# Small vectors as rows turned on TensorE, x in quarters, epsilon on VectorE and the last bias in pieces

## The chip, the cores and the metric

The kernel runs on one core of a Trainium2 chip. The metric is device time in microseconds, the median of several runs; lower is better. All times below are microseconds unless they are marked ns.

## What is computed

Two blocks in a row over x of 2 batch elements x 1024 tokens x 256, in float32, both steered by one vector cond of 256 per batch element.

```python
# block 0: a transformer block with modulated norms, 16 heads of 64, MLP of 1024
mod = silu(c) @ W_mod + b_mod
sh_msa, sc_msa, g_msa, sh_mlp, sc_mlp, g_mlp = split(mod, 6)
x = x + g_msa * attention(modulate(layernorm(x), sh_msa, sc_msa), W_qkv, W_out, b_out)
x = x + g_mlp * ff(modulate(layernorm(x), sh_mlp, sc_mlp), W1, b1, W2, b2)
# block 1: linear attention with softmax over head columns (q) and over tokens (k)
xn = layer_norm(x, norm_g, norm_b)
q, k, v = softmax(xn @ Wq + bq), softmax over tokens(xn @ Wk + bk), xn @ Wv + bv
y = q @ (k^T v) per head of 16
scale, shift = split(silu(emb) @ emb_W + emb_b, 2)
h = silu(layer_norm(y, sn_g, sn_b) * (1 + scale) + shift) @ out_W + out_b
out = x + cond * h
```

## The kernel before, in words

Tokens lie on the 128 partitions, eight tiles of 256 columns for each batch element (`xs`). Products in float32 accuracy are made of three products of rounded parts (a lead and a rest: `xnh` and `xnl`, `wh` and `wl`). The order of every engine is written out by hand, one block of code an engine, with semaphores between them; there is no planner. Each engine takes its instructions strictly in that order, so an instruction that waits holds all behind it on the same engine. The work in order:

**Start, for batch element 0.** The SP queue loads x in two halves, the first weights, then W_mod, emb_W and sixteen constants. ScalarE's queue loads `cT` (cond in columns), a third of W_mod and `cols` (b_mod in columns) (L1078 to L1080). A vector "in columns" means that its element j*128+p goes to partition p, column j: a transfer of 4-byte pieces. ScalarE makes silu(cond) (L1082). TensorE waits for it and for W_mod and `cols`, then makes four modulation columns (L1296, matmuls with 2 columns), transposes the normalised x (`layer_norm` of TensorE, L1317), makes four more columns, and goes through the list PROLOGUE: projections of q and k (L1338), score maxima (L1366), projections of v (L1346), with the eight gate products (L1303) and the embedding columns between them. VectorE beside it takes the statistics of both halves of x (L696, L708), scales both (L718), makes the affine columns from the modulation (L669 to L674), the rests `xnl` (L802), and the reductions of the score maxima. ScalarE applies the affine columns on the way out of the transposes (L1097, L1100).

**Norm chain.** For every half (4 tiles) of a norm VectorE takes the statistics `mv`; GpSimd adds epsilon (`veps`, L503) and raises to the power -1/2 (`rstd`, L505); VectorE scales (L718); TensorE transposes (L1317); ScalarE writes the result (L1097, L1100).

**Attention, two times eight pairs of heads.** TensorE's scores, maxima, sums and products with v, ScalarE's exponentials, GpSimd's additions, VectorE's maxima. It is most of the span.

**Output product, MLP, block 1.** These have weights with their rests, and residual additions on VectorE (L727) out of the four banks `y_ps`. The bias times its gate (`gbias`, made by GpSimd at L646) is added to all of `xs` by VectorE, `add_bias`, L820. For the last product (k = 2) this addition stands between the statistics of the first half of Y and its scaling:

```python
                    statistics(b, 3, h)
                    if h == 0:
                        add_bias(b, 2, slice(0, TT))
                    scale_rows(b, 3, h, Y)
                dve.wait_ge(bias_done, 3 * b + 3)
                for t in range(TT):
                    residual(b, 16, t)
```

**End of a batch element on the other engines.** ScalarE copies Y out of PSUM (L1281), loads a function table for SiLU and applies it to the transposed rows (L1100, with the table load under the same line). TensorE waits for the last copy of Y (`ya_done`) and the scaled rows, transposes the first half (L1317); for the first batch element a values projection of the next follows (L1346, twelve matmuls); three tiles of the last product (L1430), the transposes of the second half, five tiles more. SP stores `xs` in two halves.

Of the kernel before, what the change touches and what calls it, by code (L numbers as in the profile page):

```python
# [15 lines left out]
F32 = mybir.dt.float32  # L16
F32R = mybir.dt.float32r
ACT = mybir.ActivationFunctionType
ALU = mybir.AluOpType
# [19 lines left out]

ST_CREDIT = STEPS + 1  # L40
# [152 lines left out]
def dit_kernel(nc, x, cond, W_mod, b_mod, W_qkv, W_out, b_out, W1, b1, W2, b2,  # L193
               norm_g, norm_b, Wq, bq, Wk, bk, Wv, bv, emb_W, emb_b, sn_g, sn_b, out_W, out_b, out):
    with ExitStack() as ctx:
# [24 lines left out]
        b1c = sb("b1c", [P, MB])  # L220
        bkc = sb("bkc", [P, KD])
# [85 lines left out]
        cT = at("cT", [P, B, KD], F32, k1 + 16384)  # L307
        sc = at("sc", [P, B, KD], F32, k1 + 16384 + 32)
        cols = at("cols", [P, 16], F32, k1 + 16384 + 64)
        mc = at("mc", [P, 16, B], F32, k1 + 16384 + 128)  # L310
        lnp = at("lnp", [P, 4, KD], F32, k1 + 16384 + 256)
# [11 lines left out]
        def lnT_ps(b, k, h, j):  # L323
# [6 lines left out]
        cond_ld, early_ld, cols_ld, emb_ld, const_ld = (  # L330
            sem("cond_ld"), sem("early_ld"), sem("cols_ld"), sem("emb_ld"), sem("const_ld"))
# [24 lines left out]
        gbias_done, bias_done = sem("gbias_done"), sem("bias_done")  # L356
# [32 lines left out]
        def _(sp):  # L389

            for h in range(2):
                sp.dma_start(xs[:, h * 4:h * 4 + 4, :], x_v[0, :, h * 4:h * 4 + 4, :]).then_inc(x_ld[h], 16)
# [16 lines left out]
            load_w(0, 0)  # L409
            load_wv(0, 0)  # L410
            n = 0
            with nc.allow_non_contiguous_dma(reason="small vectors into columns"):
                sp.dma_start(Wm[:, :, 3 * D:5 * D], W_mod.rearrange(rows, p=P)[:, :, 3 * D:5 * D]).then_inc(cols_ld, 16)
                sp.dma_start(We[:, :, :], emb_W.rearrange(rows, p=P)).then_inc(emb_ld, 16)
                for dst, src in [(Wm[:, :, 2 * D:3 * D], W_mod.rearrange(rows, p=P)[:, :, 2 * D:3 * D]),
                                 (Wm[:, :, 5 * D:6 * D], W_mod.rearrange(rows, p=P)[:, :, 5 * D:6 * D]),
                                 (cols[:, 12:16], emb_b.rearrange("(j p) -> p j", p=P)),
                                 (gb[:, 0, :], b_mod[2 * D:3 * D].partition_broadcast(P)),
                                 (gb[:, 1, :], b_mod[5 * D:6 * D].partition_broadcast(P)),
                                 (b1c[:, :], b1.rearrange("(j p) -> p j", p=P)),  # L420
                                 (bkc[:, :], bk.rearrange("(j p) -> p j", p=P))] \
                        + [(lnp[:, n, :], v.rearrange("(j p) -> p j", p=P))
                           for n, v in enumerate((norm_g, norm_b, sn_g, sn_b))] \
                        + [(gates[:, b, 2, :], cond[b, :].partition_broadcast(P)) for b in range(B)] \
                        + [(rowbias[:, n, :], v.partition_broadcast(P)) for n, v in enumerate((b_out, b2, out_b))]:
                    sp.dma_start(dst, src).then_inc(const_ld, 16)
                    n += 1
# [53 lines left out]
        def _(pool):  # L481
# [109 lines left out]
            for b in range(B):  # L591
# [52 lines left out]
                for k in (1, 2):  # L644
                    pool.wait_ge(bias_done, 3 * b + k)
# [10 lines left out]
        def _(dve):  # L656
# [25 lines left out]
            def embedding_columns():  # L682
                dve.wait_ge(modps, 2)
                dve.wait_ge(const_ld, 16 * N_CONST_DMAS)
                for b in range(B):
                    v.tensor_tensor(mc[:, 12:16, b], ps[:, 4, 8:16].rearrange("p (j b) -> p j b", b=B)[:, :, b],
                                    cols[:, 12:16], ALU.add).then_inc(mod_step, 1)
# [129 lines left out]
            def add_bias(b, k, hs):  # L817
# [3 lines left out]
                if hs.stop == TT:  # L821
                    i.then_inc(bias_done, 1)
# [875 lines left out]
```

## Time and profile before

| | us |
|---|---|
| median of 3 runs | 1122.8 |
| lowest and highest run | 1117.0, 1122.97 |
| the profiled execution, its own time | 1122.88 |
| its span in the profile | 1121.2 |
| TensorE busy | 1081.1 |
| VectorE, ScalarE, GpSimd busy | 728.1, 732.3, 679.3 |

The span is what the profiler saw from the first instruction to the last; the execution's own time has 1.7 more around it. Times in timelines count from the start of the span. A row of a timeline gives the start, the length of a group, the engine, the line and the operation, how many instructions it merges, and in brackets how long the engine was idle before it and what ended that. Matmuls overlap, so the length of one is more than the distance to the next. PE is TensorE's matmul, PEld its weight load, DVE is VectorE, ACT is ScalarE, POOL is GpSimd; a q behind a name is the engine's queue, where it issues DMAs.

### The profile page before, as it was taken

To read this page: it belongs to the slowest core of one execution; us is meant where nothing else is said; L and a number is where in the kernel's file an instruction comes from. 1 tells how busy PE (TensorE), PEld (TensorE's weight loads), DVE (VectorE), ACT (ScalarE), POOL (GpSimd) and SP (SyncE) were. 2 spreads that over 40 slices of the span, in tenths; PEclk is the share of its full clock that TensorE was granted. 3 is DMA by queue.
4 is the path that set the end of the run, shared out by engine and by line. 5 is a ranking of instruction groups with operands and counts; after the bars stand their busy time and mean duration, and the time that the engine had idled before them with its cause. 6 is when DMAs were issued, how large, how long until landed. Compare 5 with 4: busy or idle time off the path is not lost. (4 is left out here: it accounts for less than half of the span.)

```text
span 1121.2 us, 17684 instructions
## 1 busy us (share of the span) xinstructions
PE 1081.1 (96%) x6816; PEld 710.3 (63%) x6816; DVE 728.1 (65%) x1106; ACT 732.3 (65%) x864; POOL 679.3 (61%) x379
## 2 busy tenths in 40 slices
PE   4999999999999998999999999999999999999996
PEld 4656555656556654788786566565556565458985
DVE  4656566556656668876884556565666666777675
ACT  2266777777777778484255777777777777856343
POOL 2069787979787979000113977977979797801001
PEclk9999999999999999999999999999999999999998
DMA  6000100000000010201002010000000000020100
GB/s 164 20 1 10 39 20 1 11 10 11 10 1 10 11 48 1 86 1 48 1 1 85 10 38 11 11 10 1 20 9 3 11 1 1 1 85 1 39 1 38
DMA packets 27364, 24.63 MB, mean 22 GB/s; under 512 B 6416, under 2 KB 24720, under 8 KB 27280
## 3 DMA queue, kind: packets, MB, share of 16 engines
q1 hardware_dynamic: 24928, 22.95, 6.7%
q8 instruction: 55, 0.90, 0.3%
q10 hardware_dynamic: 2352, 0.53, 0.2%
q14 instruction: 29, 0.24, 0.1%
HBM read 21.38 MB, written 2.10 MB: 21 GB/s over the span
## 5 line engine op out<-in xcount | busy, mean ns | idle before, releaser
L778 DVE TENSOR_REDUCE mpart<-ps 128x1 f32<-128x512 f32 x512 | 329.2, 685 | 206.2 <-PE ps L1366 205.5
L636 POOL TENSOR_TENSOR acc<-acc,pb 128x1024 f32<-128x1024 f32 x176 | 431.2, 2450 | 42.0 <-ACT pb L1186 22.9
L1186 ACT ACTIVATE pb<-ps 128x1024 f32<-128x1024 f32 x256 | 258.5, 1022 | 143.8 <-PE ps L1396 143.0
L1417 PE MATMUL ps<-pb,vn 128*64 128x512 f32 x1024 | 247.5, 605 | 0.9 <-ACT o_raw L1160 0.9
L1146 ACT COPY ps<-mb 128x1024 f32<-128x1024 f32 x222 | 225.8, 1017 | 18.1 <-ACT pb L1186 0.7
L1366 PE MATMUL ps<-pt 64*128 64x512 f32 x1536 | 233.1, 408 | 4.4 <-DVE mpart L778 3.8
L1366 PEld LDWEIGHTS ps<-pt 64*128 64x128 f32 x1536 | 133.6, 184 | 124.0 <-issue 86.6
L1396 PE MATMUL ps<-pt 64*128 64x512 f32 x1536 | 200.1, 391 | 3.8 <-ACT ps L1146 3.3
L1396 PEld LDWEIGHTS ps<-pt 64*128 64x128 f32 x1536 | 142.8, 184 | 46.6 <-ACT ps L1146 11.2
L503 POOL TENSOR_SCALAR veps<-mv 128x4 f32<-128x4 f32 x16 | 8.8, 549 | 210.8 <-DVE mv L708 210.7
L1417 PEld LDWEIGHTS ps<-pb,vn 128*64 128x64 f32 x1024 | 62.4, 136 | 114.2 <-issue 83.0
L765 DVE TENSOR_TENSOR pt<-ps,pt 128x512 fp32r<-128x512 f32 x64 | 44.2, 691 | 84.7 <-ACT pt L1112 84.7
L636 POOL TENSOR_TENSOR acc<-pb 128x1024 f32<-128x1024 f32 x30 | 71.6, 2386 | 43.2 <-ACT pb L1186 43.2
L743 DVE RECIPROCAL rec<-sums 128x256 f32<-128x256 f32 x52 | 90.6, 1742 | 0.0
L565 POOL TENSOR_TENSOR OT<-o_raw,rec 128x512 f32<-128x512 f32 x26 | 33.5, 1290 | 64.7 <-DVE rec L743 64.7
L1338 PE MATMUL ps<-xnh,wh 128*128 128x512 f32 x128 | 57.3, 448 | 0.0
L1097 ACT ACTIVATE xTh<-ps,affs 128x512 fp32r<-128x512 f32 x16 | 12.6, 787 | 62.2 <-PE ps L1317 62.2
L1338 PE MATMUL ps<-xnh,wl 128*128 128x512 f32 x128 | 51.5, 403 | 0.0
L1338 PE MATMUL ps<-xnl,wh 128*128 128x512 f32 x128 | 51.1, 399 | 0.0
L1140 ACT COPY mb<-ps 128x1024 f32<-128x1024 f32 x32 | 32.5, 1016 | 22.0 <-PE ps L1382 22.0
L1112 ACT CAST pt<-ps 128x512 fp32r<-128x512 f32 x64 | 37.2, 582 | 9.9 <-PE ps L1338 9.6
L1346 PE MATMUL ps<-wvh,xnh 128*128 128x256 f32 x128 | 39.6, 309 | 0.0
(161 smaller groups left out, 1641.0 us busy)
## 6 DMA issues: line engine op xcount, KB each, us to landing
wraw<-in_L_cond_W_qkv_dram SPq DMA_DIRECT2D x32, 128.0 KB, 2.3
xs<-in_x_dram SPq DMA_DIRECT2D x4, 512.0 KB, 4.6
wvraw<-in_L_cond_W_qkv_dram SPq DMA_DIRECT2D x16, 128.0 KB, 2.2
Wof<-in_L_cond_W_out_dram SPq DMA_DIRECT2D x2, 1024.0 KB, 5.4
W1s<-in_L_cond_W_dram SPq DMA_DIRECT2D x2, 1024.0 KB, 4.8
W2s<-in_L_cond_W_dram SPq DMA_DIRECT2D x2, 1024.0 KB, 7.1
out_dram<-xs SPq DMA_DIRECT2D x4, 512.0 KB, 2.7
x_next<-in_x_dram SPq DMA_DIRECT2D x2, 512.0 KB, 4.9
```

Source lines behind the costliest of these rows:

```text
L636: g_.tensor_tensor(acc[:, c, :, :], other, pb[:, s % 4, :, :], ALU.add).then_inc(presum_done, 1)
L743: i = v.reciprocal(rec[:, cs], sums[:, cs])
L765: v.tensor_tensor(dst[:, cs], ring[bank], lead[:, cs].bitcast(F32), ALU.subtract).then_inc(ring_free[bank], 1)
L778: v.tensor_reduce(mpart[:, h * TPC + t, kc:kc + 1], ring[bank], AX.X, ALU.max).then_inc(ring_free[bank], 1)
L1112: a.copy(lead[:, cs], ring[bank]).then_inc(lead_done, 1)
L1146: a.copy(st[S % 2], mb[:, :, :]).then_inc(fill_done, 1)
L1186: a.activation(pb[:, s % 4, :, :], st[s % 2], ACT.Exp, scale=DH ** -0.5).then_inc(exp_done, 1)
L1338: last = mm(ring[bank], w[:, kin, i % 2, :], xx[:, kin, cs], start=(n == 0), stop=(n == 5))
L1346: last = mm(ring[bank][:, t * 2 * P:(t + 1) * 2 * P], xx[:, kin, ts], w[:, kin, :], start=(n == 0), stop=(n == 5))
L1366: i = mm(ring[banks[h]], q[par][hs, qs], k[par][hs, ks], start=(q is qh and k is kh), stop=q is ql)
L1396: i = mm(st[s % 2][:, h, :], k[hs, ks], q[hs, qs], start=False, stop=q is ql[par], skip_group_check=True)
L1417: i = mm(o_ps[h * DH:(h + 1) * DH, :], vn[p // 2 % 2][:, t, p % 2 * P + h * DH:p % 2 * P + (h + 1) * DH], pb[:, s % 4, h, :], start=(t == ...
```

## The change

1. cond and b_mod are loaded as rows of 128 (`vecs1`, 4 and 12 rows) on ScalarE's queue ahead of W_mod; TensorE transposes them into PSUM, VectorE copies them to `cols1`. ScalarE's silu and VectorE's first affine columns wait for the copy.
2. emb_b, b1, bk, norm_g, norm_b, sn_g, sn_b are loaded as rows (`vecs2`, 22 in all) on SP's queue, transposed in one go ahead of ("v", 1) in the PROLOGUE and copied with the embedding columns.
3. TensorE transposes the identity into an unused bank 6 times before it waits for the first rows and 20 times behind their transpose.
4. x of batch element 0 comes in four DMAs for two; VectorE waits for each; the scaling of the first half stands before the statistics of the second.
5. On SP's queue the second part of W_mod goes ahead of the first value weights, emb_W behind them.
6. The epsilon goes from GpSimd to VectorE, for all sixteen halves of norms.
7. The last bias is added in four pieces of two tiles: one between the two `cm` products, one behind the scaling of the first half, two between residual additions.

```diff
+WARM = (6, 20)
...
             for h in range(2):
-                sp.dma_start(xs[:, h * 4:h * 4 + 4, :], x_v[0, :, h * 4:h * 4 + 4, :]).then_inc(x_ld[h], 16)
+                sp.dma_start(xs[:, h * 4:h * 4 + 2, :], x_v[0, :, h * 4:h * 4 + 2, :]).then_inc(xq_ld[h], 16)
+                sp.dma_start(xs[:, h * 4 + 2:h * 4 + 4, :], x_v[0, :, h * 4 + 2:h * 4 + 4, :]).then_inc(x_ld[h], 16)
...
             load_w(0, 0)
+            sp.dma_start(Wm[:, :, 3 * D:5 * D], W_mod.rearrange(rows, p=P)[:, :, 3 * D:5 * D]).then_inc(cols_ld, 16)
             load_wv(0, 0)
+            sp.dma_start(We[:, :, :], emb_W.rearrange(rows, p=P)).then_inc(emb_ld, 16)
+            r = 0
+            for src in (emb_b, b1, bk, norm_g, norm_b, sn_g, sn_b):
+                rs = slice(r, r + src.shape[0] // P)
+                sp.dma_start(vecs2[rs, :], src.rearrange("(j p) -> j p", p=P)).then_inc(vec_ld[1], 16)
+                r = rs.stop
...
-                    pool.wait_ge(mv_done, n + 1)
-                    g_.tensor_scalar(veps[:, hs], mv[:, hs, 1], EPS, 1.0, ALU.add, ALU.mult).then_inc(veps_done, 1)
                     pool.wait_ge(veps_done, n + 1)
                     g_.tensor_tensor(rstd[:, hs], veps[:, hs], nhalf[:, :], ALU.pow).then_inc(rstd_done, 1)
...
             def embedding_columns():
+                dve.wait_ge(vecT_full[1], 1)
                 dve.wait_ge(modps, 2)
-                dve.wait_ge(const_ld, 16 * N_CONST_DMAS)
+                v.tensor_copy(cols2[:, :], ps[:, 4, 16:38]).then_inc(vec_done[1], 1)
+                dve.wait_ge(vec_done[1], 1)
...
                 i.then_inc(mv_done, 1)
+                dve.wait_ge(mv_done, n + 1)
+                hs = slice(h * 4, h * 4 + 4)
+                v.tensor_scalar(veps[:, hs], mv[:, hs, 1], EPS, 1.0, ALU.add, ALU.mult).then_inc(veps_done, 1)
...
+            dve.wait_ge(vecT_full[0], 1)
+            v.tensor_copy(cols1[:, :], ps[:, 7, 0:16]).then_inc(vec_done[0], 1)
             for h in range(2):
-                dve.wait_ge(x_ld[h], 16)
-                statistics(0, 0, h, xs)
-            for h in range(2):
+                for t in range(h * 4, h * 4 + 4):
+                    if t % 2 == 0:
+                        dve.wait_ge((xq_ld if t % 4 == 0 else x_ld)[h], 16)
+                    tile_statistics(xs, t)
+                statistics(0, 0, h)
                 scale_rows(0, 0, h, xs)
+            dve.wait_ge(vec_done[0], 1)
             first_modulation()
...
                 for h in range(KD):
+                    if h == 1:
+                        add_bias(b, 2, slice(0, 2))
                     dve.wait_ge(ctx_full, b * 2 + h + 1)
...
                     statistics(b, 3, h)
+                    scale_rows(b, 3, h, Y)
                     if h == 0:
-                        add_bias(b, 2, slice(0, TT))
-                    scale_rows(b, 3, h, Y)
-                dve.wait_ge(bias_done, 3 * b + 3)
+                        add_bias(b, 2, slice(2, 4))
                 for t in range(TT):
+                    if t % 2 == 0:
+                        dve.wait_ge(bias_part, b * 4 + t // 2 + 1)
                     residual(b, 16, t)
+                    if t in (1, 2):
+                        add_bias(b, 2, slice(2 * t + 2, 2 * t + 4))
...
-                act.dma_start(cT[:, :, :], cond.rearrange("b (k p) -> p b k", p=P)).then_inc(cond_ld, 16)
-                act.dma_start(Wm[:, :, 0:2 * D], W_mod.rearrange(rows, p=P)[:, :, 0:2 * D]).then_inc(early_ld, 16)
-                act.dma_start(cols[:, 0:12], b_mod.rearrange("(j p) -> p j", p=P)).then_inc(early_ld, 16)
-            act.wait_ge(cond_ld, 16)
+            act.dma_start(vecs1[0:4, :], cond.rearrange("b (k p) -> (b k) p", p=P)).then_inc(vec_ld[0], 16)
+            act.dma_start(vecs1[4:16, :], b_mod.rearrange("(j p) -> j p", p=P)).then_inc(vec_ld[0], 16)
+            act.dma_start(Wm[:, :, 0:2 * D], W_mod.rearrange(rows, p=P)[:, :, 0:2 * D]).then_inc(early_ld, 16)
+            act.wait_ge(vec_done[0], 1)
...
             pe.wait_ge(consts, 1)
+            for n in range(WARM[0]):
+                nc.tensor.transpose(ps[:, 6, n % TPC * P:(n % TPC + 1) * P], ident[:, :], ident[:, :])
+            pe.wait_ge(vec_ld[0], 32)
+            nc.tensor.transpose(ps[:, 7, 0:16], vecs1[0:16, :], ident[0:16, 0:16]).then_inc(vecT_full[0], 1)
+            for n in range(WARM[1]):
+                nc.tensor.transpose(ps[:, 6, n % TPC * P:(n % TPC + 1) * P], ident[:, :], ident[:, :])
             pe.wait_ge(silu_done, 1)
-            pe.wait_ge(early_ld, 32)
+            pe.wait_ge(early_ld, 16)
...
+                    pe.wait_ge(vec_ld[1], 7 * 16)
+                    nc.tensor.transpose(ps[:, 4, 16:38], vecs2[0:22, :], ident[0:22, 0:22]).then_inc(vecT_full[1], 1)
...
-N_CONST_DMAS = 16
+N_CONST_DMAS = 9
```

## Rows read from the trace of the kernel before

**Rows 1.** The page: busy time of TensorE, share of the span, instructions.
```profile
PE 1081.1 (96%) x6816; PEld 710.3 (63%) x6816; DVE 728.1 (65%) x1106; ACT 732.3 (65%) x864; POOL 679.3 (61%) x379
```
**Rows 2.** Timeline of the start: start, length, engine, line, operation, count, idle before.
```profile
5.18 1.41 DVE L696 BATCH_NORM_STATS2 stat<-xs 128x6 f32<-128x256 f32 x4 [5.18 <-DMA xs<-in_x_dram]
7.18 0.19 POOL L503 TENSOR_SCALAR veps<-mv 128x4 f32<-128x4 f32 x1 [4.68 <-DVE mv L708]
7.38 1.41 DVE L696 BATCH_NORM_STATS2 stat<-xs 128x6 f32<-128x256 f32 x4 [0.38 <-DMA xs<-in_x_dram]
...
10.79 2.60 DVE L718 TENSOR_SCALAR xh_next<-xs,mv,rstd 128x256 f32<-128x256 f32 x4 [0.33 <-POOL rstd L505]
14.51 3.55 PE L1296 MATMUL ps<-sc,Wm 128*128 128x2 f32 x16 [14.51 <-DMA cols<-in_L_cond_b_mod_dram]
17.92 3.65 PE L1317 MATMUL ps<-ident,xh_next 128*128 128x128 f32 x16
...
19.11 0.78 ACT L1097 ACTIVATE xnh<-ps,affs 128x512 fp32r<-128x512 f32 x1 [13.56 <-PE ps L1317]
...
21.36 3.41 PE L1296 MATMUL ps<-sc,Wm 128*128 128x2 f32 x16
24.60 1.03 DVE L802 TENSOR_TENSOR xnl<-xn,xnh 128x512 fp32r<-128x512 f32 x1 [0.64 <-ACT xn L1100]
24.64 0.77 PE L1338 MATMUL ps<-xnh,wh 128*128 128x512 f32 x1
...
29.48 0.62 PE L1338 MATMUL ps<-xnh,wl 128*128 128x512 f32 x1
...
31.08 0.39 PE L1338 MATMUL ps<-xnh,wl 128*128 128x512 f32 x1
```
**Rows 3.** DMA issues: target and source, queue, count, KB each, us to landing.
```profile
Wm<-in_L_cond_W_mod_dram ACTq DMA_DIRECT2D x1, 512.0 KB, 7.6
...
cT<-in_cond_dram ACTq DMA_DIRECT2D x1, 2.0 KB, 4.5
cols<-in_L_cond_b_mod_dram ACTq DMA_DIRECT2D x1, 6.0 KB, 12.5
...
lnp<-in_L_cond_norm_g_dram SPq DMA_DIRECT2D x1, 1.0 KB, 2.2
```
**Rows 4.** Timeline of the end of the second batch element.
```profile
1093.82 0.35 DVE L1058 SCALAR_TENSOR_TENSOR cm<-ps,small,blockdiag 128x128 f32<-128x128 f32 x1 [0.96 <-PE ps L1639]
1098.93 2.26 DVE L820 TENSOR_TENSOR xs<-xs,gbias 128x2048 f32<-128x2048 f32 x1
1099.10 2.14 POOL L503 TENSOR_SCALAR veps<-mv 128x4 f32<-128x4 f32 x1 [26.65 <-DVE mv L708]
1101.27 0.82 ACT L1281 COPY Y<-ps 128x256 f32<-128x256 f32 x2 [0.35 <-PE ps L1653]
1102.11 1.28 ACT L1100 ACT_TABLE_LOAD   x1
1102.44 1.38 DVE L718 TENSOR_SCALAR xh<-Y,mv,rstd 128x256 f32<-128x256 f32 x4 [1.25 <-POOL rstd L505]
1104.08 1.06 PE L1317 MATMUL ps<-ident,xh 128*128 128x128 f32 x8 [2.40 <-DVE xh L718]
1104.74 1.45 ACT L1100 ACTIVATE xT<-ps,affs 128x512 f32<-128x512 f32 x2 [1.35 <-PE ps L1317]
1106.24 5.49 PE L1430 MATMUL ps<-oW,xT 128*128 128x256 f32 x12 [1.10 <-ACT xT L1100]
```
**Rows 5.** Timeline of the end of the first batch element.
```profile
584.19 0.82 ACT L1281 COPY Y<-ps 128x256 f32<-128x256 f32 x2 [0.53 <-PE ps L1653]
586.32 1.93 PE L1317 MATMUL ps<-ident,xh 128*128 128x128 f32 x8 [1.72 <-DVE xh L718]
...
590.24 2.75 PE L1430 MATMUL ps<-oW,xT 128*128 128x256 f32 x12
```
**Rows 6.** Windows in the last product: length, busy of five engines, PEclk, DMA, GB/s.
```profile
1109.00:1110.00 1.00, 1.00 (x4) 0.82 (x3) 0.00 (x0) 0.00 (x0) 0.00 (x0) 0.50 0.00 0
```

More of the change, by code:

```diff
@@ L219, in dit_kernel @@
         gbias = sb("gbias", [P, 1, D])
-        b1c = sb("b1c", [P, MB])
-        bkc = sb("bkc", [P, KD])
+        cols2 = sb("cols2", [P, 22])
+        b1c, bkc = cols2[:, 4:12], cols2[:, 12:14]
+        lnp = cols2[:, 14:22].rearrange("p (n k) -> p n k", n=4)
         nhalf = sb("nhalf", [P, TPC])
@@ L327, in dit_kernel @@
         qv_ps = [ps[:, t if t < 4 else 4 + t % 2, :] for t in range(TT)]
-        cond_ld, early_ld, cols_ld, emb_ld, const_ld = (
-            sem("cond_ld"), sem("early_ld"), sem("cols_ld"), sem("emb_ld"), sem("const_ld"))
+        early_ld, cols_ld, emb_ld, const_ld = sem("early_ld"), sem("cols_ld"), sem("emb_ld"), sem("const_ld")
+        vec_ld, vecT_full, vec_done = (
+            [sem("vec_ld0"), sem("vec_ld1")], [sem("vecT_full0"), sem("vecT_full1")], [sem("vec_done0"), sem("vec_done1")])
+        xq_ld = [sem("xq_ld0"), sem("xq_ld1")]
         tick = sem("tick")
@@ L409, in _ @@
             load_w(0, 0)
+            sp.dma_start(Wm[:, :, 3 * D:5 * D], W_mod.rearrange(rows, p=P)[:, :, 3 * D:5 * D]).then_inc(cols_ld, 16)
             load_wv(0, 0)
-            n = 0
[L412 to L427, printed above, removed]
@@ new lines, in _ @@
+            sp.dma_start(We[:, :, :], emb_W.rearrange(rows, p=P)).then_inc(emb_ld, 16)
[4 more added lines that the diff above has]
+                r = rs.stop
+            n = 0
+            for dst, src in [(Wm[:, :, 2 * D:3 * D], W_mod.rearrange(rows, p=P)[:, :, 2 * D:3 * D]),
+                             (Wm[:, :, 5 * D:6 * D], W_mod.rearrange(rows, p=P)[:, :, 5 * D:6 * D]),
+                             (gb[:, 0, :], b_mod[2 * D:3 * D].partition_broadcast(P)),
+                             (gb[:, 1, :], b_mod[5 * D:6 * D].partition_broadcast(P))] \
+                    + [(gates[:, b, 2, :], cond[b, :].partition_broadcast(P)) for b in range(B)] \
+                    + [(rowbias[:, n, :], v.partition_broadcast(P)) for n, v in enumerate((b_out, b2, out_b))]:
+                sp.dma_start(dst, src).then_inc(const_ld, 16)
+                n += 1
@@ L820, in add_bias @@
                 i = v.tensor_tensor(xs[:, hs, :], xs[:, hs, :], gbias[:, :, :].to_broadcast([P, hs.stop - hs.start, D]), ALU.add)
-                if hs.stop == TT:
+                if k == 2:
+                    i.then_inc(bias_part, 1)
+                elif hs.stop == TT:
                     i.then_inc(bias_done, 1)
@@ L1076, in _ @@
             a = nc.scalar
-            with nc.allow_non_contiguous_dma(reason="small vectors into columns"):
-                act.dma_start(cT[:, :, :], cond.rearrange("b (k p) -> p b k", p=P)).then_inc(cond_ld, 16)
-                act.dma_start(Wm[:, :, 0:2 * D], W_mod.rearrange(rows, p=P)[:, :, 0:2 * D]).then_inc(early_ld, 16)
-                act.dma_start(cols[:, 0:12], b_mod.rearrange("(j p) -> p j", p=P)).then_inc(early_ld, 16)
-            act.wait_ge(cond_ld, 16)
+            act.dma_start(vecs1[0:4, :], cond.rearrange("b (k p) -> (b k) p", p=P)).then_inc(vec_ld[0], 16)
+            act.dma_start(vecs1[4:16, :], b_mod.rearrange("(j p) -> j p", p=P)).then_inc(vec_ld[0], 16)
+            act.dma_start(Wm[:, :, 0:2 * D], W_mod.rearrange(rows, p=P)[:, :, 0:2 * D]).then_inc(early_ld, 16)
+            act.wait_ge(vec_done[0], 1)
             a.activation(sc[:, :, :], cT[:, :, :], ACT.Silu).then_inc(silu_done, 1)
```

17 lines of the change are left out of this document (9 added, 8 removed).

## The prediction

> **What bounds it now.** The first view is the page's busy time [rows 1]: TensorE is busy for 96% of the span, so what leaves another engine saves nothing unless TensorE stood waiting for it or ran at half clock. The change touches three stretches where one of these holds; the attention between them keeps its instructions, and I cost it at nothing.
>
> The second view is the timeline of the start [rows 2]. TensorE does nothing until 14.51, and what releases it is a DMA, the b_mod columns. The view of DMAs [rows 3] says why: 6 KB took 12.5 us to land, behind and beside 512 KB of W_mod that took 7.6. From 14.51 TensorE is then the chain itself: 3.55 of modulation, 3.65 of transposes, 3.41 of modulation, projections from 24.64. Durations tell its clock: a projection's matmul lasts 0.62 still at 29.48 and 0.39 at 31.08, so all up to then ran at the lower of the two levels (1.2 GHz) and what follows at 2.4. The x tiles were normalised by 13.39 (10.79 + 2.60) and waited.
>
> The third view is the end of each batch element, in the timelines of the second [rows 4] and the first [rows 5]. VectorE adds the bias to all eight tiles from 1098.93 for 2.26, and GpSimd's epsilon, 128x4, takes 2.14 beside it; elsewhere it takes 0.19 [rows 2]. Behind it stand the power on GpSimd, the scaling (1102.44), the transposes (1104.08 after 2.40 idle), ScalarE's SiLU (1104.74), the product (1106.24). In that product three tiles took 5.49, where the first batch element's took 2.75 [rows 5]: the granted clock reads 0.50 there [rows 6].
>
> **The change, part by part. Columns by rows.** Two small DMAs go out first on ScalarE's queue, 4 and 12 rows of 512 bytes; W_mod is third there, at about 1.7 instead of 1.27. It landed at 8.9 (1.27 + 7.6 [rows 3]), so I put it at 9.3, and TensorE can begin 5.2 earlier. The first column load took 4.5 on this queue, the norm vectors, alone, 2.2, the b_mod columns 12.5 [rows 3]: the ends for a row load. The nearest row is the cond load, same queue and moment, but in 512 pieces where now 4 go: I take 3.5, so both have landed by 4.8. A transpose (0.23, 3.65 / 16) and a copy of 0.2 put VectorE free at about 5.3. New is that VectorE waits here with everything else queued behind it. Its first statistics began at 5.18 when x came, so this costs 0.1; at 4.5 a load it costs 1.1, at 12.5 some 9 (rival C).
>
> **x in quarters, and the order on VectorE.** The SP queue issues four loads for two, some 0.9 more ahead of the weights, whose first reader on GpSimd comes after both powers; SP's other DMAs stay sixteen in number after W_mod, emb_W and the weights, with seven rows for seven columns. Two quarters make the old half, so x is there at about the same time. But the scaling of the first half now stands before the statistics of the second. From statistics to scaling takes 3.41 (7.38 to 10.79 [rows 2]), a scaling 1.38 alone [rows 4] and 2.60 beside GpSimd's weight split. After: 5.2 + 3.41 + 1.38 + 3.41 + 2.60 = 16.0, where it was 13.39. So the DMA goes from the path and VectorE's chain takes its place. If two tiles are done before the second quarter lands it ends 0.7 sooner, and 1.2 sooner if the weight split misses it.
>
> **The start.** TensorE does the four modulation columns (9.3 to 12.9) and the first half's transposes (to 14.7) ahead of that. From 16.0: half of 3.65 for the second half's transposes, 3.41 for the next columns, so projections at 21.3 instead of 24.64. ScalarE starts at about 16.7 (some 0.7 for the affine columns that VectorE makes after its scaling). From its start to the last of the four differences xnl were 6.5 (19.11 to 25.63); the first two, which the first projection wants, take half of that and are there at 20. The gain is **3.3**, by ends 2.2 (columns at 4.5 a load) and 5.2 (16.0 less 0.7 and 1.2). All other work of the opening hangs on these projections and moves along. The 26 turns of the identity cost nothing: at 0.23 they are 6 us of an idle 14.5. Were the vectors so late that the 20 ended after 11, they would delay the modulation. The remaining transpose (0.23), its wait and a 0.2 copy come long after the seven rows have landed: nothing.
>
> **Epsilon on VectorE.** Sixteen instructions of 0.19 move and one more wait with them. Twelve or more stand where TensorE is busy: nothing. At the two ends, the change of place of the bias does the work: from 1099.10, where GpSimd's began, scaling can start at 1102.44 - (2.14 - 0.19) = 1100.49 and ends by 1101.9.
>
> **What is late next.** The transposes also wait for the last copy of Y, which begins the row at 1101.27, two of 0.82 together, so 1102.1; the SiLU waits for its table, 1102.11 + 1.28 = 1103.4. Instead of 1104.74 it starts there: **1.3** in the second batch element. In the first, Y ends at 585.0 [rows 5] where the transposes began at 586.32, and these ran at the lower level (1.93 for eight against 1.06 [rows 4]). With 0.5 of idle time where 1.72 stood the clock should hold; then the twelve value matmuls behind the transposes are done beside ScalarE, whose table (1.28) and two SiLUs (1.45 [rows 4]) end at 587.8, and the product begins at 588.0 instead of 590.24: **2.2**. If the clock falls all the same, it is the 1.2 by which the transposes come sooner.
>
> In the second the idle time ahead of the product goes from 3.5 to some 2.2, and the nearest row is the first batch element's: idle 1.72, clock down, and up again before 590.24. So I let it fall, but come back after half the stretch that the 5.49 show: of 2.74 (5.49 - 2.75) lost, 1.2 come back. Ends: nothing and all 2.7. Second batch element: **2.5**.
>
> **Bias in pieces.** Each piece is a quarter of 2.26, 0.57. The first lies in a wait of 0.96 on VectorE [rows 4]. The second is behind the scaling, ahead of the second half's statistics: these end at about 1107, before the three products (1105.0 + 2.8 at best) let the transposes ask for them. The last two stand between the residual additions, where a product comes each 0.92 (2.75 / 3) into one of four banks: covered, and if not, at most 1.1.
>
> **Sum.** 3.3 + 2.2 + 2.5 = 8.0. The profiled execution took 1122.88 (span 1121.2, 1.7 around it), practically the median of 1122.8: 1122.9 - 8.0 = **1114.9**. Alone this case runs from 1111 (5.2 + 2.2 + 4.0) to 1118 (2.2 + 1.2 + 1.3). The runs of before lie 6 apart, and I read that as what the clock can do.
>
> **Rivals. A: the clock stays up.** The turned identity lifts it, and from then on TensorE no longer sets the start: ScalarE at 16.7, last difference 6.5 later, the third projection done at 23.9 instead of 31.47, so 7.6. With 2.2 and 4.0 at the ends that is 13.8: 1109.1. Against it: from 14.51 TensorE was busy without a gap in matmuls of two columns and in transposes, and the level rose only after 29.48 [rows 2]; and it would stand idle from 14 to 16 again. The Trainium skill (TensorE: Matmul & The Clock Gate, The HAM clock gate) says that what releases the throttle is a matter of time spent on sustained matmuls, not of their number or form; by that the twenty turns would do and 1109.1 would be the time. The trace bears it out badly, so it has 0.2.
>
> **B: the start gives nothing.** Projections begin 3.3 earlier, but the clock rises no earlier than now, and the slow matmuls eat the gain; at the end it stays down as long as before. What is left is 2.2 + 1.3: 1119.4. For it: rises and falls follow no instruction that I can name. Against: in [rows 2] the rise came after 4.8 of projections or a little more, which would come sooner. 0.16.
>
> **C: VectorE waits for the vectors.** If the b_mod rows take the 12.5 of the old columns (for it: the queue still shares the engines with x and W_mod; against: 12 pieces for 1536, and now ahead of W_mod), VectorE is free at 14.3, 9.1 late, and the start loses 5.8 instead of winning 3.3: 1122.9 + 5.8 - 4.7 = 1124.0, slower. It decides from a landing at about 12.8, where the 8.0 are eaten. 0.06.
>
> My forecast keeps 0.58. A measurement of this kernel tells 0.5%, 5.6 us, from no change. Below 1117.2 lie A and most of the forecast: 0.72. C beyond 1128.5, or a wait that I don't see: 0.04. The rest 0.24. The range of 8 in 10 goes from inside A to B: 1108.8 to 1119.8.
>
> **What would show it.** Right: TensorE's first modulation at 9 to 10 and released by W_mod; VectorE's copy before 5.5; second half scaled at about 16, projections at 21 to 22 with matmuls of 0.63; no epsilon of over 0.3; SiLU at the ends right behind its table load. Wrong: projections of 0.39 from the first (A), the same rise near 30 (B), statistics that begin after 7 (C), or a TensorE wait in the opening on the seven rows or the constants.

## The result, and the profile after

The changed kernel takes **1112.8 us** (median of nine runs, 1109.8 to 1115.9). The kernel before took 1122.5 beside it (nine runs, 1116.5 to 1123.2). The ratio is 0.9943, its interval 0.992 to 0.9966: faster by 0.6%, some 6 us. The runs of the kernel before fall in two groups, near 1117 and near 1123 (28 and 42 of all 70), so a median jumps with the share of each, and the profiled one is of the second; by means the gain is 6.8 (1120.2 to 1113.4), by medians 9.7, and by the two profiled executions 7.0 (own times 1122.88 and 1115.85, spans 1121.2 and 1114.1). The forecast was 8.0 and 1114.9, with a range of 1108.8 to 1119.8.

TensorE's share of the span on the page of the changed kernel (busy time, share, instructions; the line that answers to [rows 1]):

```profile
PE 1085.5 (97%) x6844; PEld 713.9 (64%) x6844; DVE 731.5 (66%) x1130; ACT 732.1 (66%) x864; POOL 671.4 (60%) x363
```

TensorE works 4.4 us more in a span that is 7.1 shorter: 11.5 us less of idle time. The turned identities alone fill 5.5 of them (1.54 + 4.00), in time that TensorE would have waited, and that saves nothing; the other 6.0 are most of the gain.

**The start.** Its timeline, changed kernel, three engines one after the other (columns as in [rows 2]):

```profile
4.97 0.28 PE L1462 MATMUL ps<-ident,vecs 16*128 16x16 f32 x1 [0.87 <-DMA vecs<-in_L_cond_b_mod_dram]
5.18 4.00 PE L1464 MATMUL ps<-ident 128*128 128x128 f32 x20
10.71 2.44 PE L1315 MATMUL ps<-sc,Wm 128*128 128x2 f32 x16 [1.52 <-DMA Wm<-in_L_cond_W_mod_dram]
...
15.86 1.97 PE L1336 MATMUL ps<-ident,xh_next 128*128 128x128 f32 x8 [0.90 <-DVE xh_next L726]
17.62 3.41 PE L1315 MATMUL ps<-sc,Wm 128*128 128x2 f32 x16
20.90 0.77 PE L1357 MATMUL ps<-xnh,wh 128*128 128x512 f32 x1
...
5.29 0.17 DVE L869 COPY cols<-ps 128x16 f32<-128x16 f32 x1 [5.29 <-PE ps L1462]
5.38 1.40 DVE L701 BATCH_NORM_STATS2 stat<-xs 128x6 f32<-128x256 f32 x4
8.69 1.38 DVE L726 TENSOR_SCALAR xh_next<-xs,mv,rstd 128x256 f32<-128x256 f32 x4 [1.29 <-POOL rstd L508]
9.99 1.40 DVE L701 BATCH_NORM_STATS2 stat<-xs 128x6 f32<-128x256 f32 x4
13.20 2.61 DVE L726 TENSOR_SCALAR xh_next<-xs,mv,rstd 128x256 f32<-128x256 f32 x4 [1.20 <-POOL rstd L508]
...
16.39 0.78 ACT L1116 ACTIVATE xnh<-ps,affs 128x512 fp32r<-128x512 f32 x1 [10.69 <-DVE affs L677]
```

Read against [rows 2]: the modulation is no longer released by the b_mod columns at 14.51 but by W_mod at 10.71. Then VectorE sets the pace: the transposes at 15.86 wait 0.90 for its second scaling, as the forecast had it (16.0), and the projections begin at 20.90 instead of 24.64. W_mod itself took longer (the view of DMAs, changed kernel):

```profile
Wm<-in_L_cond_W_mod_dram ACTq DMA_DIRECT2D x1, 512.0 KB, 8.9
```

**The ends of the batch elements.** First the second one, answering to [rows 4] (its last four rows there end at 1106.24), then the first, answering to [rows 5]:

```profile
1088.21 0.68 DVE L828 TENSOR_TENSOR xs<-xs,gbias 128x512 f32<-128x512 f32 x1
1089.25 0.35 DVE L1075 SCALAR_TENSOR_TENSOR cm<-ps,small,blockdiag 128x128 f32<-128x128 f32 x1 [0.36 <-PE ps L1666]
...
1094.73 1.01 POOL L508 TENSOR_TENSOR rstd<-veps,nhalf 128x4 f32<-128x4 f32 x1 [26.93 <-DVE veps L717]
1095.84 1.38 DVE L726 TENSOR_SCALAR xh<-Y,mv,rstd 128x256 f32<-128x256 f32 x4 [1.19 <-POOL rstd L508]
1096.70 0.82 ACT L1300 COPY Y<-ps 128x256 f32<-128x256 f32 x2 [0.35 <-PE ps L1680]
...
1097.54 1.28 ACT L1119 ACT_TABLE_LOAD   x1
1097.65 1.06 PE L1336 MATMUL ps<-ident,xh 128*128 128x128 f32 x8 [0.54 <-ACT Y L1300]
1098.83 1.45 ACT L1119 ACTIVATE xT<-ps,affs 128x512 f32<-128x512 f32 x2
1100.33 4.54 PE L1449 MATMUL ps<-oW,xT 128*128 128x256 f32 x12 [1.62 <-ACT xT L1119]
...
582.59 1.09 PE L1336 MATMUL ps<-ident,xh 128*128 128x128 f32 x8 [0.46 <-ACT Y L1300]
...
585.35 2.86 PE L1449 MATMUL ps<-oW,xT 128*128 128x256 f32 x12 [0.24 <-ACT xT L1119]
```

The scaling now starts before the last Y copies and not behind the bias. The transposes wait for ScalarE's copy of Y, no more for VectorE, and the SiLU (1098.83) stands right behind its table. From the last Y copies to the SiLU it is 2.13 where it was 3.47 (1104.74 - 1101.27 in [rows 4]). In the first batch element the transposes take 1.09 where they took 1.93: the clock no longer fell.

**Where the 7.1 us of span come from.** Each row is one instruction (or group) found in both traces, by its start, or by its end where the row says done; a step's gain is the difference of the last column from row to row.

| instruction | before | after | earlier by |
|---|---|---|---|
| first projection matmul | 24.64 | 20.90 | 3.74 |
| embedding's modulation columns | 41.34 | 37.30 | 4.04 |
| third gate product (L1303, now L1322) | 45.55 | 43.24 | **2.31** |
| last matmul on Y, first batch element, done | 584.61 | 582.13 | 2.48 |
| product, first batch element | 590.24 | 585.35 | 4.89 |
| last matmul on Y, second batch element, done | 1101.68 | 1097.11 | 4.57 |
| product, second batch element | 1106.24 | 1100.33 | 5.91 |
| last matmul of the kernel, done | 1117.61 | 1110.57 | 7.04 |

Between the second and the third row 1.7 us go back. The same stretch of the changed kernel, by windows (columns as in [rows 6]) and in TensorE's timeline:

```profile
38.00:39.00 1.00, 1.00 (x11) 1.00 (x10) 0.15 (x1) 0.00 (x0) 0.00 (x0) 1.00 0.00 0
40.00:42.00 2.00, 2.00 (x11) 1.87 (x9) 0.00 (x0) 0.00 (x0) 0.00 (x0) 0.50 0.00 0
...
43.00:44.00 1.00, 1.00 (x8) 0.71 (x5) 0.65 (x2) 0.00 (x0) 0.00 (x0) 1.00 0.00 0
```
```profile
37.30 1.84 PE L1315 MATMUL ps<-sc,We 128*128 128x2 f32 x16
39.07 0.24 PE L1490 MATMUL ps<-ident,vecs 22*128 22x22 f32 x1
...
39.62 0.41 PE L1365 MATMUL ps<-wvh,xnl 128*128 128x256 f32 x1
...
43.90 0.28 PE L1365 MATMUL ps<-wvh,xnl 128*128 128x256 f32 x1
```

The granted clock is at 2.4 GHz during the sixteen matmuls of two columns, falls to 1.2 right behind them though TensorE is busy for all of 38 to 44, and is back at 43. The same matmul of 256 columns takes 0.41 there and 0.28 after. Nothing in the forecast had this. The fall isn't the whole 1.7: from the sixteen matmuls to the first value matmul it is 1.94 (37.30 to 39.24) where it was 1.70 (41.34 to 43.04), and the 0.24 between them is the transpose of the 22 rows, L1490. The clock's part is 1.5.

### The profile page after: what moved, and what is told of

Read it like the earlier page. It is cut to its first block and busy times, and to the rows that moved or that the text cites. A ratio compares the mean times of both kernels' runs of the same rounds, so it can differ in the third digit from the quotient of the medians.

```text
span 1114.1 us, 17757 instructions
## 1 busy us (share of the span) xinstructions
PE 1085.5 (97%) x6844; PEld 713.9 (64%) x6844; DVE 731.5 (66%) x1130; ACT 732.1 (66%) x864; POOL 671.4 (60%) x363
## 5 line engine op out<-in xcount | busy, mean ns | idle before, releaser
L508 POOL TENSOR_TENSOR rstd<-veps,nhalf 128x4 f32<-128x4 f32 x16 | 18.1, 1130 | 220.1 <-DVE veps L717 220.1
L1116 ACT ACTIVATE xTh<-ps,affs 128x512 fp32r<-128x512 f32 x16 | 12.6, 787 | 62.8 <-PE ps L1336 62.8
```

## The experiments

Means are of a kernel's own runs; the mean of the kernel before in the same comparison stands beside them. One comparison holds e0 to e3, a second e4 to e7, a third e8 to e10.

| kernel | runs | mean | before | ratio (interval) | projections at |
|---|---|---|---|---|---|
| e0 changed kernel again | 12 | 1114.2 | 1120.4 | 0.9952 (0.9933 to 0.9971) | 21.03 |
| e1 no turns | 12 | 1114.0 | 1120.4 | 0.994 (0.9922 to 0.9959) | 21.21 |
| e2 columns | 12 | 1115.5 | 1120.4 | 0.996 (0.994 to 0.998) | 22.55 |
| e3 bias whole | 12 | 1118.0 | 1120.4 | 0.9976 (0.9959 to 0.9994) | 20.79 |
| e4 only the bias later | 10 | 1116.0 | 1121.5 | 0.995 (0.993 to 0.997) | 24.66 |
| e5 old order | 6 | 1113.2 | 1121.5 | 0.9924 (0.9901 to 0.9946) | 19.40 |
| e6 columns later | 6 | 1112.1 | 1121.5 | 0.9913 (0.9893 to 0.9934) | 17.46 |
| e7 spread | 6 | 1112.3 | 1121.5 | 0.9915 (0.9895 to 0.9935) | 21.10 |
| e8 = e6 + spread | 6 | 1111.1 | 1120.2 | 0.992 (0.9892 to 0.9949) | 17.49 |
| e9 = e8 + old order | 6 | 1109.5 | 1120.2 | 0.9906 (0.9878 to 0.9935) | 16.25 |
| e10 = e9, no turns | 6 | 1110.2 | 1120.2 | 0.9911 (0.988 to 0.9942) | 16.53 |

**e0, the changed kernel once more.** No edit.

> The changed kernel itself once more, on the chip of the next three, as their measure. Theory: 0.6% under the kernel before, the bound by the first nine runs; in the profile projections at 20.9, released as before, the last copy of Y at once followed by the transposes. The stretches of lower clock are not at the same places as in the first trace: if the fall at 39.1 (12 value matmuls of 0.41 behind the embedding columns) is chance, it may be missing here, and then the prologue is 1.7 shorter.

Mean 1114.2, and the clock fell at the same place again: TensorE at 0.95 of full speed from 38 to 40, 0.50 from 40 to 42, 0.70 from 42 to 44. So the loss of 1.7 wasn't an accident of one profile. The start did differ. W_mod had landed by 9.38, the first sixteen columns took 1.84 and the eight transposes behind them 1.07, all at 2.4 GHz, and the granted clock fell at about 12.5, while TensorE stood idle for 3.84 until VectorE's second scaling. The projections still began at 21.03.

**e1, the identity isn't turned.**

```
-WARM = (6, 20)
+WARM = (0, 0)
```

> Without the 26 turns of the identity. Theory (they lift the clock, but it falls again at 12, in the modulation columns, before anything waits for TensorE): the first modulation columns take 3.5 instead of 2.44, the first transposes follow at 14.2 instead of 13.0, the second ones end at 17.9 to 18.0 instead of 17.8, projections at 21.3 to 21.5 instead of 20.9: 0.5 slower, under 0.1% and not measurable by the clock on the wall. Rival (the turns carry the start): projections at the old 24.6 or the rise of the clock 3 later, 3 to 4 slower, 0.3%.

The time is that of e0 (1114.0). TensorE's timeline of the start says why:

```profile
8.89 3.54 PE L1315 MATMUL ps<-sc,Wm 128*128 128x2 f32 x16 [3.32 <-DMA Wm<-in_L_cond_W_mod_dram]
12.29 1.95 PE L1336 MATMUL ps<-ident,xh_next 128*128 128x128 f32 x8
16.17 1.97 PE L1336 MATMUL ps<-ident,xh_next 128*128 128x128 f32 x8 [1.93 <-DVE xh_next L726]
```

Without the turns the four columns take 3.54 instead of 2.44, so the turns did lift the clock. In the changed kernel's windows it stays up until 12 and falls in the next microsecond, busy as TensorE is in both (it had stood idle for 1.52 until 10.71):

```profile
11.00:12.00 1.00, 1.00 (x11) 1.00 (x10) 0.93 (x7) 0.00 (x0) 0.00 (x0) 0.96 1.05 378
12.00:13.00 1.00, 1.00 (x6) 1.00 (x6) 0.00 (x1) 0.00 (x0) 0.92 (x1) 0.50 1.07 357
```

But at that time TensorE is ahead of VectorE, and e1 waits 1.93 for the second scaling where the changed kernel waits 0.90. What the turns save is idle time either way.

**e2, the small vectors as columns again,** the rest of the change kept: x in quarters, the order on VectorE, epsilon, the bias in pieces, the turns.

```
-            act.dma_start(vecs1[0:4, :], cond.rearrange("b (k p) -> (b k) p", p=P)).then_inc(vec_ld[0], 16)
-            act.dma_start(vecs1[4:16, :], b_mod.rearrange("(j p) -> j p", p=P)).then_inc(vec_ld[0], 16)
+                act.dma_start(cT[:, :, :], cond.rearrange("b (k p) -> p b k", p=P)).then_inc(vec_ld[0], 16)
...
+                act.dma_start(cols[:, 0:12], b_mod.rearrange("(j p) -> p j", p=P)).then_inc(early_ld, 16)
```

> The whole change, but the small vectors come again as columns of 4-byte pieces, on the queues and in the order of before. Theory (the rows are the whole gain at the start): first modulation column at 14.5, released by the b_mod columns, then 3.5 + 3.6 + 3.4 at the lower level: projections at 24.6, 3.7 later than in the changed kernel, so 0.3% slower than it and 0.3% faster than before. Rival (quarters of x, the order on the queues and the turns do it): projections at 21 to 22 all the same, no difference from the changed kernel.

The wait is back, the price isn't: 1.3 over e0 by means, where 3.7 were expected, and the intervals of e0 and e2 overlap, so the time doesn't show what the rows are worth; only the wait does. TensorE's timeline of e2:

```profile
13.67 3.54 PE L1312 MATMUL ps<-sc,Wm 128*128 128x2 f32 x16 [5.64 <-DMA cols<-in_L_cond_b_mod_dram]
...
20.52 2.17 PE L1312 MATMUL ps<-sc,Wm 128*128 128x2 f32 x16
22.55 0.48 PE L1354 MATMUL ps<-xnh,wh 128*128 128x512 f32 x1
22.86 0.40 PE L1354 MATMUL ps<-xnl,wh 128*128 128x512 f32 x1
```

The columns landed 0.8 earlier than in the kernel before. The clock then rose at 21.2, during the second sixteen (2.17 for 3.41), and the first projections ran at 2.4 GHz. Nor did it fall behind the embedding's columns, though those stand in one row here as well, at 37.05. The first value matmul behind the third gate product begins at 41.61; in the changed kernel it begins at 43.59. So a start that is 1.5 later was 2.0 ahead by then, by the clock and, for 0.24, by the transpose that e2 doesn't have. Of e2's runs four were near 1112.3 and eight between 1116.2 and 1117.9: the profile is of the first kind. A kernel's runs differ by more than this part is worth.

**e3, the bias in one piece at its old place,** ahead of the scaling, epsilon left on VectorE.

```
-                    scale_rows(b, 3, h, Y)
...
-                        add_bias(b, 2, slice(2, 4))
+                        add_bias(b, 2, slice(0, TT))
+                    scale_rows(b, 3, h, Y)
```

> The whole change, but the last bias is added in one piece at its old place, ahead of the scaling, with epsilon on VectorE. Theory (the place of the bias is what counts, because VectorE's addition of 2.26 stands in GpSimd's way whichever small instruction it meets): the power takes 2.1 or starts late instead of 1.01, the scaling starts 3.3 to 3.4 after the aggregation's end instead of 1.8, product 1.2 to 1.8 later in each batch element and the clock down longer: 3 to 5 slower in all than the changed kernel, 0.3 to 0.4%. Rival (epsilon on VectorE does it, since GpSimd's power starts before the addition can take anything from it): the same time as the changed kernel within 1.

3.9 over e0, inside what was expected. The timeline of its second end:

```profile
1095.41 2.28 DVE L828 TENSOR_TENSOR xs<-xs,gbias 128x2048 f32<-128x2048 f32 x1
1095.58 2.98 POOL L508 TENSOR_TENSOR rstd<-veps,nhalf 128x4 f32<-128x4 f32 x1 [26.93 <-DVE veps L717]
...
1102.46 5.49 PE L1445 MATMUL ps<-oW,xT 128*128 128x256 f32 x12 [1.10 <-ACT xT L1115]
```

The power, elsewhere 1.01, takes 2.98: the 2.14 that epsilon took in [rows 4] is now on the next GpSimd instruction. Moving epsilon off GpSimd does nothing while the addition still runs beside GpSimd. The last product's 5.49 are back too.

**e4, the kernel before with the one edit turned round:** the bias in one piece behind the scaling, epsilon on GpSimd.

```
+                    scale_rows(b, 3, h, Y)
...
-                    scale_rows(b, 3, h, Y)
```

> The kernel before with one line moved: the last bias, in one piece, stands behind the scaling of the first half; epsilon stays on GpSimd. Theory (the place of the bias is the whole gain at the two ends): epsilon takes 0.19 instead of 2.14, the first product begins 2.2 and 1.3 sooner behind the last matmul on Y, 3 to 4.5 faster than before in all, 0.3 to 0.4%. The one piece of 2.26 puts the second half's scaling 1.7 later than in the changed kernel, which costs up to 0.9 where the clock is up. Rival (epsilon had to leave GpSimd): epsilon or the power still takes over 2 and nothing is gained.

5.5 faster than the kernel before in the same comparison, 4.6 against the mean of the kernel before over all comparisons (1120.6). One line of order holds most of the gain. Its second end:

```profile
1097.63 0.20 POOL L503 TENSOR_SCALAR veps<-mv 128x4 f32<-128x4 f32 x1 [26.66 <-DVE mv L708]
...
1100.32 2.28 DVE L820 TENSOR_TENSOR xs<-xs,gbias 128x2048 f32<-128x2048 f32 x1
...
1103.43 2.86 PE L1430 MATMUL ps<-oW,xT 128*128 128x256 f32 x12 [1.67 <-ACT xT L1100]
...
1107.25 1.09 PE L1317 MATMUL ps<-ident,xh 128*128 128x128 f32 x8 [0.96 <-DVE xh L718]
```

Epsilon takes 0.20 on GpSimd once nothing large runs beside it. The wait of 0.96 in the last row is what the pieces are for: the whole addition delays the second half's statistics, so its scaling is late for TensorE. With pieces that wait is gone in the changed kernel.

**e5, both statistics ahead of both scalings again** (the old order on VectorE, the rest of the change kept).

```
+            for h in range(2):
```

> The whole change, with the statistics of both halves of x ahead of both scalings, as before. Theory (with the columns gone VectorE's chain sets the start): second half scaled at 13.5 to 14 instead of 15.8 to 16.0, ScalarE's first affine row at 14.5 to 15 instead of 16.4, and then TensorE is the bound, projections at 19.2 to 20.2 instead of 20.9 to 21.2: 1 to 1.8 faster than the changed kernel, 0.1%. Rival (TensorE's modulation and transposes were the bound all along): projections stay at 20.9.

The projections begin at 19.40, 1.6 before e0's. The mean is 1.0 lower, which is within the runs' own spread. The profile also shows a wait that the changed kernel's order hides; VectorE's timeline:

```profile
9.03 0.75 DVE L701 BATCH_NORM_STATS2 stat<-xs 128x6 f32<-128x256 f32 x2 [0.84 <-DMA xs<-in_x_dram]
```

The last quarter of x is there only at 9.0; in [rows 2] all of x was there at 7.4. With four loads the last is issued at 2.17, where the second of two was issued before 1.65; that the number of loads is the whole reason is argued, as the queues' other loads moved too. In the old order it is a wait, in the new one it lies behind the first scaling.

**e6, less ahead of the first projection:** the affine columns made ahead of the second scaling, and modulation columns 6 to 9 behind the second projection on TensorE.

```
+                if h == 1:
+                    dve.wait_ge(vec_done[0], 1)
+                    first_modulation()
...
+                if item == ("proj", 1):
+                    pe.wait_ge(msa_step, 2)
+                    pe.wait_ge(cols_ld, 16)
+                    for n, j in enumerate((6, 7, 8, 9)):
+                        i = modulation_column(0, 4 + n, j)
```

> The whole change, with the first affine columns on VectorE ahead of the second scaling, and the second set of modulation columns on TensorE behind projections 0 and 1 instead of ahead of them. Theory (what stands ahead of the projections is VectorE's order and 3.4 of narrow matmuls at the lower level): ScalarE starts at 15.0 instead of 16.4, projections at about 18.6 to 19 instead of 21.0, the clock rises up to 2 sooner, and the third projection is done 2 to 3 sooner: 0.2% faster than the changed kernel. Rival (the clock rises by its own time, near 25.5): the third projection ends within 1 of 27.5 and nothing is gained.

ScalarE starts at 12.57, where it started at 16.39, and the projections begin at 17.46. The mean falls by 2.1 against e0; by the ratios it is 4.4, each with an interval of 2 either side. The clock didn't fall between 28 and 44 in this profile.

**e7, the embedding's four columns one by one,** each between wider work. The kernel that ran has this edit alone on the changed kernel; e8 has it on top of e6.

```
-EMBEDDING_BEFORE = ("v", 1)
+SPREAD = [("v", 0), ("max", 0, 3), ("max", 0, 4), ("v", 1)]
...
-                if item == EMBEDDING_BEFORE:
+                if item in SPREAD:
+                    n = SPREAD.index(item)
```

> As the one before, and the four embedding columns stand one by one ahead of four items of the opening instead of 16 matmuls of 2 columns in a row. In all four traces that take the vectors as rows so far (with the bias whole and without the turns too) the clock fell between 39 and 40, right behind these 16, and stayed down for 3.4. Theory (the row of narrow matmuls lets it fall): no fall there, 12 value matmuls at 0.28 instead of 0.41, 1.7 faster than the one before. Rival (it falls by its own time, whatever runs): the fall stays between 35 and 43.

1.9 below e0 by means (4.1 by ratios), with projections that begin at the same time. The windows of that stretch, where e0 and the changed kernel show 0.50, and one of the four groups in TensorE's timeline:

```profile
38.00:40.00 2.00, 2.00 (x15) 1.75 (x14) 1.29 (x2) 0.00 (x0) 0.32 (x1) 1.00 0.00 0
40.00:42.00 2.00, 2.00 (x16) 1.45 (x15) 0.07 (x1) 0.59 (x1) 0.00 (x0) 1.00 0.00 0
```
```profile
38.69 0.50 PE L1315 MATMUL ps<-sc,We 128*128 128x2 f32 x4
```

The same sixteen matmuls, the same busy engine, and no fall in this profile. The third gate product begins at 41.83, in e0 at 43.59: 1.76 earlier, although the projections began 0.07 later. That the row alone brings the fall isn't shown, since e6 has it and no fall.

**e8, e6 and e7 together.**

> Both edits together, the later modulation columns and the spread embedding columns. (The kernel of e7 had the spread alone, on the changed kernel: it was to be built on e6 and was not.) Theory (two gains at different places, 3 at the start and 1.7 behind the embedding columns when these let the clock fall): projections at 17.5, no fall of the clock between 30 and 45, mean 1110.5, some 0.3% faster than the changed kernel. Rival (e6's trace had no fall there, so that the spread adds nothing once the start is earlier): mean 1112, as e6 and e7 each.

Mean 1111.1, 1.0 below e6 by own times; the ratios (0.992 and 0.9913) don't tell them apart. No fall between 30 and 55.

**e9, e8 with e5's order.**

> As e8, with the statistics of both halves of x ahead of both scalings again. In e5 the last quarter of x came only at 9.0, so the first scaling goes from 8.7 to about 10.3, the second ends at 13.8 to 15.0 instead of 15.8. Theory: second transposes at 14 to 15 instead of 15.8, projections at 16 to 17 instead of 17.5; 0.5 to 1 faster than e8, not measurable. Rival (the first half's scaling is what ScalarE's affine rows and the first projection wait for, and it comes 1.6 later): projections at 17.5 to 18.5, nothing gained.

The best version: 1109.5 by mean, 1109.6 by median (1108.0 to 1110.9), some 4 to 5 us below the changed kernel and 11 below the one before (1120.2). TensorE's timeline:

```profile
9.29 2.17 PE L1318 MATMUL ps<-sc,Wm 128*128 128x2 f32 x16
11.48 1.09 PE L1339 MATMUL ps<-ident,xh_next 128*128 128x128 f32 x8
14.63 1.97 PE L1339 MATMUL ps<-ident,xh_next 128*128 128x128 f32 x8 [2.06 <-DVE xh_next L726]
16.25 0.78 PE L1360 MATMUL ps<-xnh,wh 128*128 128x512 f32 x1
```

Transposes of 1.09 for eight and then, behind 2.06 of idle time, of 1.97: the clock that the turns had lifted goes again while TensorE waits for VectorE.

**e10, e9 without the turns.** The edit is that of e1.

> As e9, without the turns of the identity. Here the first affine columns stand on the path, so what the turns do to the first modulation columns counts. Theory: these take 3.4 to 3.5 instead of 1.85 and end at 12.5 to 13 instead of 10.8; ScalarE starts 0.5 to 1.3 later and projections come 0.5 to 1.3 later than in e9. Rival (the turns are of no use anywhere): projections within 0.3 of e9's.

```profile
8.41 3.54 PE L1318 MATMUL ps<-sc,Wm 128*128 128x2 f32 x16 [2.90 <-DMA Wm<-in_L_cond_W_mod_dram]
11.81 1.95 PE L1339 MATMUL ps<-ident,xh_next 128*128 128x128 f32 x8
14.91 1.97 PE L1339 MATMUL ps<-ident,xh_next 128*128 128x128 f32 x8 [1.15 <-DVE xh_next L726]
16.53 0.78 PE L1360 MATMUL ps<-xnh,wh 128*128 128x512 f32 x1
```

The first transposes end at 13.8 instead of 12.6 and TensorE waits 1.15 instead of 2.06; the projections begin 0.28 later. The means differ by 0.7, less than the spread of either. The turns are worth 0.28 at the start of the projections even where the start has been shortened; whether they are worth anything in the time, these runs can't tell.

## Why the prediction was right, and where it wasn't

The time is 2.1 below the forecast, inside the range; the profiled execution is 1.0 above it. "Faster" had 0.72. The gain was forecast as 8.0 and is 6.8 by means and 7.0 between two profiled executions. The forecast's 1122.9 stands in the upper group of the kernel before, and the median of 1112.8 in the lower part of the changed kernel's runs (five up to 1112.8, four from 1114.9), so how near the two medians come to the forecast is partly luck.

**Columns by rows: right.** Both row loads had landed by 4.97 (forecast: by 4.8), VectorE had its columns at 5.46 (5.3), and its statistics began at 5.38 where they began at 5.18. TensorE's release passed to W_mod. That landed at 10.6 instead of 9.3, without effect, as the second half's transposes waited for VectorE and not for the modulation. Rival C, with VectorE waiting until 14.3, is gone by the copy at 5.29. What this part is worth in time stays open, as e2 lost only 1.3 by taking it back.

**The chain of VectorE takes the DMA's place: right.** Second half scaled at 15.8 (forecast 16.0), ScalarE from 16.39 (16.7), projections at 20.90 (21.3). The term of 3.3 measured 3.74. The forecast counted the order of the scaling as a delay, and e5 and e9 measured it by undoing it: projections 1.6 and 1.2 earlier.

**"All other work of the opening hangs on these projections and moves along": this step failed.** It held up to 37.3, where the work was 4.04 earlier. Then 1.7 went back, in the changed kernel and in e0: 1.5 by the clock, which fell behind the embedding's sixteen narrow matmuls, and 0.24 by the transpose of the 22 rows. The forecast had put that transpose at nothing because its rows would long have landed; they had, but TensorE was the bound there, and each such instruction costs its length. e7 took the row apart, its profile has no fall, and the mean was 1.9 lower. The term of the start, forecast as 3.3, was thus worth some 2.3 to 2.5 in the end: 2.31 at the third gate product and 2.48 at the first batch element's last matmul on Y in the table above, 2.4 by means between the kernel before and e3, which has the whole start and not the gain of the ends. The forecast also had x there "at about the same time"; its last quarter came 1.6 later (e5), hidden behind the first scaling.

**The turns cost nothing and hold no clock: right for the time.** Rival A was half true: the clock did rise with them, and the modulation took 2.44. It went again before the projections, in this profile at 12 with TensorE busy for 1.3 behind an idle 1.52; in e0, e3, e5 and e7 to e9 it held through the sixteen columns and the eight transposes (1.07 to 1.09) and fell while TensorE waited for VectorE. Rival A's price stood on projections that run at the full level from the first; they took 0.63 each until about 25.6. The Trainium skill (TensorE: Matmul & The Clock Gate, The HAM clock gate) would have a sustained run of matmuls lift the clock whatever their number. For the turns the trace agrees, as the clock was up behind them. For the projections it disagrees: TensorE of the changed kernel was busy without a gap from 15.86, with transposes, two-column matmuls and projections, and at 1.2 GHz until 25.6. Rival B, the rise near 30 as before, is out by the same 25.6: the rise moved along with the projections.

**Epsilon's engine nothing, the bias's place everything: right.** e3 and e4 are its two proofs, one from each side. e3 puts the addition back and loses 3.9 with epsilon on VectorE; e4 moves the addition alone and gains about as much (4.6 to 5.5), with epsilon still on GpSimd at 0.20.

**The ends: right, the sizes close.** First batch element 2.41 (4.89 - 2.48; forecast 2.2), with the clock held as supposed. Second: 1.34 by the order (5.91 - 4.57; forecast 1.3), and 1.13 by the last product and what follows (7.04 - 5.91; forecast 1.2). That last term was a choice between nothing and 2.7, and it depends on the execution: with the addition behind the scaling the three tiles took 4.54 in five profiles (this one, e1, e5, e9, e10) and 2.86 in six (e0, e2, e4, e6, e7, e8), and only in the two with the addition ahead, the kernel before and e3, 5.49. That the middle value I took is what this one profile has is luck; e0, the same kernel, has 2.86.

**Pieces: right.** The first lies in the gap ahead of the context multiplication, which shrank from 0.96 to 0.36 [rows 4]. A piece took 0.68, not the 0.57 of a quarter of 2.26. The 1107 that the forecast gives for the second half's statistics is by its own steps the end of their scaling: 1101.9 + 0.57 + 1.40 + 0.38 is 1104.3, and epsilon, power and scaling come behind. In the changed kernel that scaling ended at 1102.33 (1100.95 + 1.38), and the transposes at 1104.71 didn't wait for it. e4 puts the price of one piece at the 0.96 of TensorE's wait in the second batch element.

**Sum.** Forecast 3.3 + 2.2 + 2.5 = 8.0; in the profile 3.74 + 0.30 (to the embedding) - 1.73 (1.49 the clock's fall, 0.24 the transpose) + 0.17 (over the first batch element) + 2.41 - 0.32 (over the second) + 1.34 + 1.13 = 7.04.

**What stays open.** Behind sixteen narrow matmuls in a row the clock fell in five profiles (the changed kernel, e0, e1, e3, e5). It didn't in four others that have such a row (the kernel before at 41.34, e4 at 41.60, e2 at 37.05, e6 at 34.13). So the row isn't the whole cause, and its place in time isn't either, as the falls came behind rows at 35.82 to 37.64; e7 to e10, with the row taken apart, show no fall. What else decides, no run here separates. One candidate is untested: the transpose of the 22 rows stands right behind the row in all five profiles with a fall, and it is missing in three of the four without one (the kernel before, e2, e4); only e6 has it and no fall, and in e7 to e10 it stands behind four narrow matmuls instead of sixteen. The two groups of times of the kernel before differ in the clock: of its 61 runs beside e0 to e10 each of the 37 near 1123 has a mean granted clock of 0.995, each of the 24 near 1117 one of 0.997 or 0.998. Why an execution gets the one or the other isn't shown. Nor does that mean catch everything: e4's runs also fall in two groups, near 1114.4 and 1118.5, at 0.998 to 1.0 in both, and in the kernel before and e1 the windows of the start read 1.00 where the durations (0.63) show 1.2 GHz.

## What to carry to other kernels

Before moving a small instruction from a stalled engine, look at what runs beside it. Here a large addition on VectorE stalled both GpSimd instructions that were tried beside it, and putting the addition behind the chain gave most of the gain. When a DMA leaves the path, write out the chain that becomes last, here statistics, power, scaling, transposes; then ask which of its steps the next instruction truly needs, which together with the spread embedding columns gave e9 its 4 to 5 us. And an earlier start isn't banked until the clock has been read over the stretch behind it: here a long row of narrow matmuls did better spread between wide ones (e7).

## What the hardware showed that was not expected

- The power, 128x4, took 2.98 beside VectorE's 2.28 addition of two operands and 1.01 alone. It ended at 1098.56, 0.87 behind the addition's end at 1097.69. The Trainium skill (SBUF — State Buffer, Who interferes with whom) says that a VectorE instruction with both inputs in SBUF contends with GpSimd's reads, and the trace agrees: the power stood from 1095.58 until the addition ended, 2.11, and then took nearly what it takes alone.
- The granted clock fell to 1.2 GHz while TensorE was busy all the time, behind sixteen matmuls of two columns that took 1.84 in all, and stayed there for some 3 us, in five of nine profiles that have the row. With the same sixteen in four groups of four (0.50 to 0.61 each) it stayed at 2.4 GHz in all four.
- From the first projection to the rise of the clock (by the durations of the matmuls) it took 5.3 us in the kernel before, 4.7 in the changed one, 3.9 in e9 and 1.1 in e6, and in e2 the rise came 1.3 ahead of it. Similar work at the start doesn't bring the same moment.
- The same 512 KB of W_mod on the same queue took 7.6 and 8.9 from issue to landing.
